# Three of four VectorE sums of x in a Strassen-Winograd product become accumulating transfers

## The diff under test

Only the sum for PC stays on VectorE. The sums for PF (s3: A21 in place, plus A11), PE_ (s2: A11 in place, plus sig) and PD (s4: A12 in place, plus A11) are made by transfers with accumulation that GpSimd issues, chained by semaphores. Since such a transfer adds, several operands carry the opposite sign: the weights of PC, PE_, PF and PG are combined with other operations, those of PD and PG are negated as they are split, and the results are turned back on eviction. A21 is now overwritten too, so it is loaded again into sig for the squares; A11's reload and its squares move from the end of the first stage and the second stage's start to steps 17 to 21, the squares of A12 from steps 23 on to steps 24 on, and A21's squares and the start of z1 are at steps 22 to 25.

```diff
-            if i in (PC, PE_):
+            if i == PC:
                 return sig_part(j)
-            return x_part({PA: A11, PB: A12, PD: A12, PF: A11, PG: A22}[i], j)
+            return x_part({PA: A11, PB: A12, PE_: A11, PD: A12, PF: A21, PG: A22}[i], j)
...
-                sp.wait_ge(x_lo_ready, {A12: PD, A11: PF}[q] * STEPS + j)
+                sp.wait_ge(x_lo_ready, {A12: PD, A11: PE_, A21: PC}[q] * STEPS + j)
+                if q == A11:
+                    sp.wait_ge(s4_summed[j], 16)
+                if q == A21:
+                    sp.wait_ge(s2_summed[j], 16)
...
-                if 23 <= n < 23 + STEPS:
-                    load_again(A11, n - 23, r11_loaded)
+                if 14 <= n < 14 + STEPS:
+                    load_again(A21, n - 14, r21_loaded)
+                if 17 <= n < 17 + STEPS:
+                    load_again(A11, n - 17, r11_loaded)
...
+            def sum_s3(j):
+                gp.wait_ge(x_combined, j + 1)
+                gp.wait_ge(x_loaded[A11][j], 16)
+                gp.dma_start(x_part(A21, j), x_part(A11, j), accum_op=ALU.add).then_inc(s3_summed[j], 16)
+
+            def sum_s2(j):
+
+                gp.wait_ge(x_combined, j + 1)
+                gp.wait_ge(x_lo_ready, PA * STEPS + j)
+                gp.wait_ge(s3_summed[j], 16)
+                gp.dma_start(x_part(A11, j), sig_part(j), accum_op=ALU.add).then_inc(s2_summed[j], 16)
+
+            def sum_s4(j):
+
+                if j == 0:
+                    gp.wait_ge(x0_lo_ready, 2)
+                else:
+                    gp.wait_ge(x_lo_ready, j)
+                gp.wait_ge(s2_summed[j], 16)
+                gp.dma_start(x_part(A12, j), x_part(A11, j), accum_op=ALU.add).then_inc(s4_summed[j], 16)
+
+            sum_s3(0)
+            sum_s3(1)
+            sum_s2(0)
+            sum_s3(2)
+            sum_s2(1)
+            sum_s4(0)
+            sum_s3(3)
+            sum_s2(2)
+            sum_s4(1)
+            sum_s2(3)
+            sum_s4(2)
+            sum_s4(3)
...
-                if i in (PC, PE_, PD, PF):
+                if i == PC:
                     eng.wait_ge(x_combined, x_combinings(n))
+                elif i in (PE_, PD, PF):
+                    eng.wait_ge({PE_: s2_summed, PD: s4_summed, PF: s3_summed}[i][j], 16)
...
                 if n in (20, 21):
-                    begin_z1(2 * (n - 20))
-                    begin_z1(2 * (n - 20) + 1)
+                    square_x(A11, 2 * (n - 20))
+                    square_x(A11, 2 * (n - 20) + 1)
                 if 22 <= n < 26:
                     square_x(A21, n - 22)
-                if n in (23, 24):
-                    square_x(A12, n - 23)
-                if 25 <= n:
-                    square_x(A11, n - 25)
+                    begin_z1(n - 22)
+                if 24 <= n:
+                    square_x(A12, n - 24)
...
                 if m == 0:
                     square_x(A22, 1)
-                    square_x(A11, 3)
...
                 if m == 3:
-                    square_x(A12, 2)
                     square_f(f22, 3, 0)
                 if m == 4:
-                    square_x(A12, 3)
                     square_f(f21, 2, 1)
...
-                if i == PE_:
-
-                    dve.wait_ge(x_loaded[A11][j], 16)
-                    nc.vector.tensor_tensor(sig_part(j), sig_part(j), x_part(A11, j), ALU.subtract
-                                            ).then_inc(x_combined, 1)
-                if i == PD:
-                    nc.vector.tensor_tensor(x_part(A12, j), x_part(A12, j), sig_part(j), ALU.subtract
-                                            ).then_inc(x_combined, 1)
-                if i == PF:
-                    nc.vector.tensor_tensor(x_part(A11, j), x_part(A11, j), x_part(A21, j), ALU.subtract
-                                            ).then_inc(x_combined, 1)
```

More of the change, by code:

```diff
@@ L126, in build @@
         w_loaded = [sem(f"w_loaded{i}") for i in range(RING)]
+        s2_summed = [sem(f"s2_summed{j}") for j in range(STEPS)]
+        s3_summed = [sem(f"s3_summed{j}") for j in range(STEPS)]
+        s4_summed = [sem(f"s4_summed{j}") for j in range(STEPS)]
+        r21_loaded = [sem(f"r21_loaded{j}") for j in range(STEPS)]
         r12_loaded = [sem(f"r12_loaded{j}") for j in range(STEPS)]
@@ L211, in x_combinings @@
         def x_combinings(n):
-            return sum(m // STEPS in (PC, PE_, PD, PF) for m in range(n + 1))
+            return sum(m // STEPS == PC for m in range(n + 1))
         def w_combinings(n):
@@ L261, in load_again @@
             def load_again(q, j, loaded):
-                sp.wait_ge(x_lo_ready, {A12: PD, A11: PF}[q] * STEPS + j)
+                sp.wait_ge(x_lo_ready, {A12: PD, A11: PE_, A21: PC}[q] * STEPS + j)
[3 more added lines that the diff above has]
+                    sp.wait_ge(s2_summed[j], 16)
                 kh, bh = X_HALVES[q]
                 k = kh * 8 + 2 * j
-                sp.dma_start(x_part(q, j), xT[k:k + 2, :, bh * NB:(bh + 1) * NB].rearrange("a p n -> p a n")
+                sp.dma_start(sig_part(j) if q == A21 else x_part(q, j),
+                             xT[k:k + 2, :, bh * NB:(bh + 1) * NB].rearrange("a p n -> p a n")
                              ).then_inc(loaded[j], 16)
@@ L510, in leading @@
                     eng.wait_ge(w_loaded[n % RING], w_landed(n))
-                nc.scalar.copy(sta_hi[n % RING][:], w_source(n)).then_inc(w_hi_ready, 1)
+                if i in (PD, PG):
+                    nc.scalar.mul(sta_hi[n % RING][:], w_source(n), -1.0).then_inc(w_hi_ready, 1)
+                else:
+                    nc.scalar.copy(sta_hi[n % RING][:], w_source(n)).then_inc(w_hi_ready, 1)
                 if n == 1:
                     return
-                if i in (PC, PE_, PD, PF):
+                if i == PC:
                     eng.wait_ge(x_combined, x_combinings(n))
+                elif i in (PE_, PD, PF):
+                    eng.wait_ge({PE_: s2_summed, PD: s4_summed, PF: s3_summed}[i][j], 16)
                 else:
@@ L535, in evict @@
                     else:
-                        nc.scalar.activation(lin[:, j, :], bank, ACT.Identity, bias=b_sb[:, 0, j % DT:j % DT + 1]
+                        nc.scalar.activation(lin[:, j, :], bank, ACT.Identity, bias=b_sb[:, 0, j % DT:j % DT + 1],
+                                             scale=-1.0 if i in (PE_, PG) else 1.0
                                              ).then_inc(act_evicted, 1)
@@ L544, in begin_z1 @@
             def begin_z1(j):
-                eng.wait_ge(x_combined, x_combinings(PD * STEPS + j))
-                nc.scalar.activation(sig_part(j), x_part(A21, j), ACT.Square).then_inc(z1_begun, 1)
+                eng.wait_ge(r_squared[A21], j + 1)
+                nc.scalar.activation(sig_part(j), sig_part(j), ACT.Square).then_inc(z1_begun, 1)
             def square_x(q, j):
+                source = x_part(q, j)
                 if q == A12:
@@ L554, in square_x @@
                 elif q == A21:
-                    eng.wait_ge(x_combined, x_combinings(PF * STEPS + j))
-                    eng.wait_ge(z1_begun, j + 1)
+                    eng.wait_ge(r21_loaded[j], 16)
+                    eng.wait_ge(x_lo_ready, PF * STEPS + j)
+                    source = sig_part(j)
                 else:
                     eng.wait_ge(x_lo_ready, PG * STEPS + j)
-                nc.scalar.activation(x_part(q, j), x_part(q, j), ACT.Square).then_inc(r_squared[q], 1)
+                nc.scalar.activation(x_part(q, j), source, ACT.Square).then_inc(r_squared[q], 1)
             def square_f(f, b, h):
@@ L721, in combine_w @@
                 if i == PC:
-                    out, a, b = tau_part(j), w_part(n, 0), w_part(n, 1)
+                    out, a, b, op = tau_part(j), w_part(n, 0), w_part(n, 1), ALU.add
                 elif i == PE_:
-                    out, a, b = tau_part(j), w_part(n, 0), tau_part(j)
+                    out, a, b, op = tau_part(j), w_part(n, 0), tau_part(j), ALU.subtract
                 elif i == PF:
-                    out, a, b = w_part(n, 0), w_part(n, 0), w_part(n, 1)
+                    out, a, b, op = w_part(n, 0), w_part(n, 1), w_part(n, 0), ALU.subtract
                 else:
-                    out, a, b = w_part(n, 0), w_part(n, 0), tau_part(j)
-                nc.vector.tensor_tensor(out, a, b, ALU.subtract).then_inc(w_combined, 1)
+                    out, a, b, op = w_part(n, 0), w_part(n, 0), tau_part(j), ALU.add
+                nc.vector.tensor_tensor(out, a, b, op).then_inc(w_combined, 1)
             def rest_w(n, source):
                 dve.wait_ge(w_hi_ready, n)
-                nc.vector.tensor_tensor(sta_lo[n % RING][:], source, sta_hi[n % RING][:].bitcast(F32), ALU.subtract
-                                        ).then_inc(w_lo_ready, 1)
+                hi = sta_hi[n % RING][:].bitcast(F32)
+                if n // STEPS in (PD, PG):
```

(8 more changed lines are left out.)

## What the kernel has to compute

```python
sum_emb = sae_features @ emb
sum_sq = sae_features * sae_features @ (emb * emb)
interaction = 0.5 * (sum_emb * sum_emb - sum_sq)
h = jax.nn.relu(interaction @ mlp1_w.T + mlp1_b)
interaction_out = h @ mlp2_w.T + mlp2_b
linear_out = sae_features @ linear_w.T + linear_b
return linear_out + interaction_out
```

## Baseline

| what | value |
|---|---|
| median of 3 runs | 286.04 us (285.85 to 286.26) |
| the profiled execution's own time | 285.97 us |
| its span in the trace | 284.2 us |
| TensorE busy (PE) | 277.5 us, 98% |
| VectorE busy (DVE) | 196.2 us, 69% |
| ScalarE busy (ACT) | 153.8 us, 54% |
| mean granted TensorE clock | 1.00 |
| DMA traffic | 49.50 MB |

### One profiled run, no edit

How to read it: one execution, slowest core, us unless ns; L and a number is a source line. 1 busy time by engine, 2 the same in 40 slices (tenths; PEclk the granted TensorE clock), 3 DMA queues, 4 the chain that set the end, 5 groups by cost and what they waited for, 6 DMA issues and landing times. The chain is left out here.

```text
span 284.2 us, 3216 instructions
## 1 busy us (share of the span) xinstructions
PE 277.5 (98%) x1219; PEld 226.0 (80%) x1219; DVE 196.2 (69%) x195; ACT 153.8 (54%) x172; POOL 16.0 (6%) x22
## 2 busy tenths in 40 slices
PE   6999999999999999999999999999999999999996
PEld 2788888788888888888888877688888888888885
DVE  2665449999987687985941579989979984523232
ACT  3346543454454447667763999685694655453000
POOL 0000000000000000000220612700000000000000
PEclk9999999999999999999999999999999999999999
DMA  6999996523244899579799699999600000000223
GB/s 197 376 371 372 371 360 207 187 75 125 98 149 150 265 288 291 177 211 366 202 275 217 125 197 195 182 202 205 228 1 0 2 0 0 2 0 0 110 77 111
DMA packets 35487, 49.50 MB, mean 174 GB/s; under 512 B 2320, under 2 KB 25104, under 8 KB 35472
## 3 DMA queue, kind: packets, MB, share of 16 engines
q1 hardware_dynamic: 32448, 39.34, 42.1%
q0 software_dynamic: 2592, 9.44, 17.6%
q10 hardware_dynamic: 432, 0.52, 0.7%
HBM read 37.75 MB, written 2.10 MB: 140 GB/s over the span
## 5 line engine op out<-in xcount | busy, mean ns | idle before, releaser
L373 PE MATMUL psum<-mov_hi,sta_hi 128*128 128x512 f32 x224 | 85.7, 391 | 1.5 <-ACT sta_hi L621 0.8
L373 PE MATMUL psum<-mov_hi,sta_lo 128*128 128x512 f32 x224 | 85.2, 390 | 0.0
L373 PE MATMUL psum<-mov_lo,sta_hi 128*128 128x512 f32 x224 | 85.1, 389 | 0.0
L373 PEld LDWEIGHTS psum<-mov_hi,sta_hi 128*128 128x128 f32 x224 | 41.8, 188 | 12.3 <-ACT sta_hi L621 1.3
L373 PEld LDWEIGHTS psum<-mov_hi,sta_lo 128*128 128x128 f32 x224 | 42.0, 188 | 9.0 <-DVE sta_lo L801 0.4
L373 PEld LDWEIGHTS psum<-mov_lo,sta_hi 128*128 128x128 f32 x224 | 42.0, 188 | 8.7
L373 PE MATMUL psum<-qm_hi,qs_hi 128*128 128x512 f32 x112 | 43.9, 392 | 1.2 <-DVE qm_lo L767 1.2
L373 PE MATMUL psum<-qm_hi,qs_lo 128*128 128x512 f32 x112 | 43.6, 389 | 0.0
L373 PE MATMUL psum<-qm_lo,qs_hi 128*128 128x512 f32 x112 | 43.6, 389 | 0.0
L511 ACT CAST sta_hi<-w_raw 128x1024 fp32r<-128x1024 f32 x19 | 20.0, 1053 | 38.2 <-PE psum L373 23.9
L733 DVE TENSOR_TENSOR sta_lo<-w_raw,sta_hi 128x1024 fp32r<-128x1024 f32 x19 | 23.2, 1223 | 19.5 <-ACT sta_hi L511 19.5
(11 more groups left out here) (71 smaller groups left out, 328.7 us busy)
## 6 DMA issues: line engine op xcount, KB each, us to landing
x<-xT SPq DMA_DIRECT2D x23, 512.0 KB, 8.6
w_raw<-emb SPq DMA_DIRECT2D x35, 256.0 KB, 3.7
w_raw<-linT SPq DMA_DIRECT2D x35, 256.0 KB, 4.8
f<-emb SPq DMA_DIRECT2D x8, 512.0 KB, 6.4
x<-x POOLq DMA_DIRECT2D x8, 512.0 KB, 7.1
sig<-x POOLq DMA_DIRECT2D x4, 512.0 KB, 8.9
x<-sig POOLq DMA_DIRECT2D x4, 512.0 KB, 7.9
outT<-lin SPq DMA_DIRECT2D x7, 256.0 KB, 2.0
```

What stands on the lines that cost most here:

```text
L373: return nc.tensor.matmul(psum[:, bank, :], sta[:, st, d * P:(d + 1) * P], mov[:, mt, :], start=start, stop=stop, skip_group_check=skip)
```

## On the chip

Change in run time: +3.2%.

The kernel got slower: 295.32 us against 286.15 us for the kernel before, measured beside it, a ratio of 1.032 with a 95% interval of 1.0295 to 1.0345. That is 9.2 us, and 7.7 us above the upper end of the predicted range. The profiled executions differ by as much: spans of 294.1 and 284.2 us.

What follows compares the result with a forecast made beforehand. The prediction took TensorE to bound the kernel. From 286.04 us it subtracted 1.2 us for closed second-stage waits and added 1.1 us for late step 10 weights: about 286.0 us, range 284.7 to 287.6.

Steps and rivals of the forecast that it cites:

- Only TensorE's idle time can move the end: Whole kernel: TensorE is busy 277.5 of 284.2 us at full clock, so only its idle time can move the end.
- Twelve VectorE sums buy nothing directly: First stage: twelve sums of about 1.22 us each leave VectorE; from the PE_ steps on they delay no matmul.
- moved ScalarE squares buy 1.2 us: Second stage's start: moving three squares out closes two TensorE waits on qm_lo, 0.7 and 0.5 us; gain 1.2 us.
- The first transfer delays step 10's weights by 1.1 us: First stage, near 42 us: s3(0) makes step 10's weights, issued from 43.03, land 1.1 us later, all reaching TensorE.
- The later sums have slack: First stage, sums after the first transfer: they have slack; s2(0) should land near 58 us and is needed near 70.
- The strongest way to another side, 287.7 us: First stage: s3 and s2 delay weights of steps 10 and 11 by their full 2.8 us, or chained sums come late.

## Review

### Why the prediction was wrong

**Main cause.** The change added twelve accumulating transfers between 42 and 90 us, and the weight loads of the first stage, which share the DMA engines with them, came late. Each transfer occupied all 16 DMA engines for about 2.8 us on average (28.5% of a span of 294.1 us over the 30 of the kernel), about twice the 1.5 us of a plain copy of the same size. Step 11's weights landed 15.0 us after the issue of their last piece, VectorE waited 6.44 us for them, and TensorE, which was busy for 98% of the kernel before and bounded it, waited 8.3 us in the first stage after its start where it had waited 0.34 us, and ran at a lower clock behind the two longest waits. With the same transfers as plain copies, everything else kept, the kernel took 284.8 us against 295.3; with all twelve cut to an eighth of the columns it took 284.3. The accumulation made the loss, not the number of transfers, their chain or their issues, and not the bytes that the queue moved.

**Only TensorE's idle time can move the end: right in the main, with one term missing.** 8.0 us of new waits, about 3.2 us of clock (an estimate) and 1.2 us given back make about the 9.9 us between the spans. The clock is not idle time, and the prediction had no term for it.

**Twelve VectorE sums buy nothing directly, moved ScalarE squares buy 1.2 us: right in direction and about in size.** TensorE's two waits on qm_lo, the low parts of the second stage's operands that VectorE makes, are gone from the changed kernel's trace, and the first two casts to qm_hi on ScalarE, which stood 2.86 us apart with two squares between them, stand 1.91 us apart with one. With all twelve transfers cut to an eighth of the columns the gain of the change shows, 1.6 us under the kernel before (284.27 against 285.91). No run puts the squares back alone, so that they are the reason is read from the traces.

**The first transfer delays step 10's weights by 1.1 us: the mechanism right, the size half of it.** With this one transfer full and the other eleven cut to an eighth of the columns the kernel took 2.1 us more than with all twelve cut; the weights were taken up 1.9 us later than in the kernel before, and TensorE waited 2.41 us at step 9, where it had waited 0.34. The estimate took it that 1.7 of the transfer's 2.8 us would find free DMA time between 44 and 50 us; by the 1.9 us only about 0.9 us of it did.

**The later sums have slack: the step that failed.** The prediction asked whether a sum arrives in time for its own consumer, and it does: no cast in the changed kernel's trace waits for an accumulating transfer, and the first transfer into A11 had landed by 58.44 us, as forecast. It put the cost of the eleven later transfers to everything else that uses the engines at nothing, and that cost is most of the loss: 2.1 of the 11 us between the kernel with all twelve cut to an eighth and the whole change came with the first transfer, about 9 with the eleven others. A sum over the stretch, from numbers that were already there, would have warned (an estimate): before, DMA was busy for 0.45 x 48 = 21.6 us from 42 to 90 us; twelve transfers at 2.8 us add 33.6 us; 55 us don't go into 48. By the same sum all twelve cut to an eighth make 31 us, four full ones and eight cut 39, twelve plain copies 40, and none of these kernels was more than 1 us slower than the kernel before. Nearer to the loss, from 42 us to the landing of step 11's weights at 64.9 lie six transfers (issued at 42.11, 46.64, 48.69, 54.70, 55.51 and 58.44 us), 16.8 us, and the weights of steps 10 and 11, 1 MB each, at the price of plain copies about 6 us: together about 23 us in a stretch of 22.9, and the weights of step 12, issued from 56.16 us, are not yet counted. With only the four transfers into A21 full and the other eight cut to an eighth, step 11's weights came without a wait and the kernel took 287.3 us. So the loss doesn't go by the number of transfers: about 2 us for the first, 1 for the next three, 8 for the last eight; the large wait came only where the slack of step 11's weights was used up.

The Trainium skill, page "DMA: Bandwidth & Descriptors", section "Issuing engines are not separate DMA queues", states that transfers issued by ScalarE, SyncE or GpSimd end up on the same 16 DMA engines and interleave there. The traces agree: with one full GpSimd transfer issued at 42.00 us, weights whose loads SyncE issues from 42.84 us on were taken up 1.9 us later than before.

**The strongest way to another side, 287.7 us: the right mechanism, far too small.** (Its terms, 286.04 - 1.2 + 2.8, give 287.6.) It bounded the delay by one transfer's 2.8 us and had no term for a backlog, nor for the clock. After the wait of 2.67 us that ended at 58.13 us the granted clock was 0.67 from 58 to 62 us, and after that of 4.33 us 0.62 from 70 to 74, a mix of 2.4 and 1.2 GHz; about 3.2 us of the loss are that, with the 0.90 from 62 to 66 us. The fall did not follow every such wait: in the kernel without the reload of A21 the clock was 1.00 from 58 to 62 us, behind a wait of 2.61 us.

**Ruled out.** With the reload of A21 left out the kernel took 298.0 us in both of two measurements, and A11's earlier reload is issued from 93.04 us, behind all the waits, so the reloads aren't the cause; why that kernel is some 3 us slower than the whole change is only partly explained.

### What to carry to other kernels

Work moved from an engine with time to spare to accumulating transfers is paid for in DMA time, here 2.8 us of all engines for half a megabyte where VectorE took 1.22 us that nothing waited for. Before such a move add up the DMA share of the whole stretch with the new transfers in it, at the price of the accumulating transfers that the trace already shows, and then look at which loads behind them have the least slack. That a transfer arrives in time for its consumer says nothing of the loads that it pushes back.

### What the runs showed of the hardware

An accumulating transfer from SBUF to SBUF took 2.8 us of all 16 engines, a plain copy of the same 512 KB from the same queue 1.5 us, and an accumulating one of an eighth of the columns still about 0.8 us, each an average worked out from the share of queue q0. A DMA share of 0.99 with plain copies moved 330 GB/s and cost the kernel nothing; a share of 1.01 with twelve full accumulating ones moved 237 GB/s and cost 9.2 us, and the same share with four full and eight cut to an eighth moved 252 GB/s and cost 0.9 us (all from 42 to 90 us).
